# A three-block Perceiver layer: the drain behind the last cross attention written out per engine, with its PSUM chunks placed by a table

## What was changed

Steps 16 to 20 are no longer run through `even` and `odd`. Each engine has a written list of its operations for them instead, so that the order is chosen for each engine alone. A table gives every PSUM chunk of the drain its place in one of the eight banks and its turn there; the chunks of the drain are no longer bound to their stage's own banks. GpSimd has the split of h (p14 and p15) ahead of all scatters. ScalarE has all eight `l_exp` before the GELUs of p12 to p15, and the GELUs of p12 to p15 no longer load the table of Exp behind them. Matmuls that only keep TensorE busy are fewer and elsewhere. The arithmetic, the batches of the routing and the expert block are as they were. The sync engine's loads wait on the same chunks, at their new places.

```diff
--- before.py
+++ after.py
-BATCH_OF_STEP = {NG: 0, NG + 2: 1, NG + 4: 2}
-SCATTERED_IN_STEP = {NG: (0, 3), NG + 1: (3, 8), NG + 2: (8, 13), NG + 4: (13, 15)}
...
+        return self.late.get((name, self.index(g))) or self.place[self.key(name, g)]
+
+    def count(self, name, g, bank, use):
+        return use if (name, self.index(g)) in self.late else self.turn(g) * self.uses[bank] + (self.before[bank] + use)
...
-    R = Banks(0, 1, [("rank", n) for n in range(len(BATCHES))], XF.after(NG // 2))
-    E = Banks(0, 8, [(n, r) for r in range(RING) for n in ("z", "hA", "hB", "y")],
-              {**XF.after(NG // 2), **XB.after(NG // 2), **LF.after(NG // 2), **LB.after(NG // 2), **F.after(NG // 2),
-               **R.after(1)})
+    R = Banks(0, 0, [], 0)
+    p11, p12, p13, p14, p15 = DRAINED = tuple(Pair(n // 2, n % 2) for n in range(NG - LAGS[-1], NG))
+
+
+    drain = {
+        0: [(R, ("rank", 0), 0), (XB, "out", p15), (LB, "out", p12), (LB, ("heads", 3), p13),
+            (F, "h", p12), (F, "gate", p11), (F, "w2", p15), (F, "gate", p14), (F, "zr", p15)],
...
+    counts = {**XF.after(NG // 2)}
+    for stage, name, g in itertools.chain(*drain.values()):
+        if stage is not R:
+            bank, count = stage.at(name, g)
+            counts[bank] = min(count, counts.get(bank, count))
+    for bank, chunks in drain.items():
+        for stage, name, g in chunks:
+            stage.late[name, stage.index(g)] = bank, counts[bank]
+            counts[bank] += 1
+    E = Banks(0, 8, [(n, r) for r in range(RING) for n in ("z", "hA", "hB", "y")], counts)
...
-            for s in range(last, NG + LAGS[-1]):
+                even(Pair(h, 0), Pair(h - 1, 1), Pair(h - 2, 1), Pair(h - 2, 0), Pair(h - 3, 1), Pair(h, 1))
+                odd(Pair(h, 1), Pair(h, 0), Pair(h - 1, 0), Pair(h - 2, 1), Pair(h - 2, 0), Pair(h + 1, 0))
+            for s in range(last, NG):
...
+            def keep_busy(n, stage, name, g):
+
+                bank, _ = chunk(stage, name, g)
                 for _ in range(n):
-                    mm(ps[bank][:, 0:P], ident[:], ident[:], start=True, stop=True)
+                    mm(bank[:, 0:P], ident[:], ident[:], start=True, stop=True)
...
-            keep_busy(6)
-            rank(len(BATCHES) - 1)
-            keep_busy(24)
+            x_pv(p15, 0)
+            f_inputs(p11)
+            x_pv(p15, 1)
+            x_pv(p15, 2)
+            l_av(p12, 0)
+            rank(0)
+            x_pv(p15, 3)
+            turn(p15, XB, o_x, 0)
+            l_av(p12, 1)
+            l_values(p13, 0)
+            turn(p15, XB, o_x, 1)
+            f_up(p11)
+            l_values(p13, 1)
+            turn(p12, LB, o_l, 0)
+            out_projection(p15, XB, ot_x, wo_x)
+            turn(p12, LB, o_l, 1)
+            l_scores(p13)
+            out_projection(p12, LB, ot_l, wo_l)
+            l_inputs(p14)
+            l_av(p13, 0)
+            l_av(p13, 1)
+            l_qk(p14, 0)
+            l_qk(p14, 1)
+            l_qk(p14, 2)
+            turn(p13, LB, o_l, 0)
+            f_down(p11)
+            turn(p13, LB, o_l, 1)
+            l_qk(p14, 3)
+            l_qk(p14, 4)
+            l_qk(p14, 5)
+            f_inputs(p12)
+            out_projection(p13, LB, ot_l, wo_l)
+            l_qk(p14, 6)
+            l_qk(p14, 7)
+            l_values(p14, 0)
+            f_up(p12)
+            l_values(p14, 1)
+            r_inputs(p11)
+            l_scores(p14)
+            f_inputs(p13)
+            r_gate(p11)
+            keep_busy(2, LB, ("heads", 0), p14)
+            l_av(p14, 0)
+            l_av(p14, 1)
+            f_down(p12)
+            l_values(p15, 0)
+            l_values(p15, 1)
+            turn(p14, LB, o_l, 0)
+            turn(p14, LB, o_l, 1)
+            l_scores(p15)
+            out_projection(p14, LB, ot_l, wo_l)
+            l_av(p15, 0)
+            f_up(p13)
+            l_av(p15, 1)
+            r_inputs(p12)
+            f_down(p13)
+            f_inputs(p14)
+            turn(p15, LB, o_l, 0)
+            turn(p15, LB, o_l, 1)
+            f_up(p14)
+            out_projection(p15, LB, ot_l, wo_l)
+            r_gate(p12)
+            r_inputs(p13)
+            f_down(p14)
+            keep_busy(6, F, "h", p15)
+            f_inputs(p15)
+            r_gate(p13)
+            f_up(p15)
+            rank(1)
+            r_inputs(p14)
+            f_down(p15)
+            r_gate(p14)
+            keep_busy(7, R, ("rank", 2), 0)
+            rank(2)
+            r_inputs(p15)
+            r_gate(p15)
+            keep_busy(7, R, ("rank", 3), 0)
+            rank(3)
+            keep_busy(24, E, ("hB", 0), 0)
...
+            def f_gelu(g, exp_follows=True):
...
+                if exp_follows:
+                    nc.scalar.activation(exp_of_zero[:], zero[:], ACT.Exp).then_inc(table_in, 1)
+                    act.wait_ge(table_in, g.n + 1)
...
+            l_values(p13, 0)
+            x_turned(p15, 1)
+            x_turned(p15, 0)
+            l_turned(p12, 0)
+            l_values(p13, 1)
+            l_turned(p12, 1)
+            f_gelu(p11, exp_follows=True)
+            l_exp(p14, 0)
+            l_exp(p14, 1)
+            l_turned(p13, 0)
+            l_exp(p14, 2)
+            l_turned(p13, 1)
+            l_exp(p14, 3)
+            l_exp(p14, 4)
+            l_exp(p14, 5)
+            l_exp(p14, 6)
+            l_exp(p14, 7)
+            l_values(p14, 0)
+            l_values(p14, 1)
+            f_gelu(p12, exp_follows=False)
+            l_values(p15, 0)
+            l_turned(p14, 0)
+            l_turned(p14, 1)
+            l_values(p15, 1)
+            f_gelu(p13, exp_follows=False)
+            l_turned(p15, 0)
+            l_turned(p15, 1)
+            f_gelu(p14, exp_follows=False)
+            f_gelu(p15, exp_follows=False)
...
-            route_choose(len(BATCHES) - 1)
-            route_slots(len(BATCHES) - 1)
+            divide_heads(p15, XB, 0, o_x, of_x)
+            route_choose(0)
+            divide_heads(p15, XB, 1, o_x, of_x)
+            affine_out(p11, F, "h", f_t, 6)
+            divide_heads(p15, XB, 2, o_x, of_x)
+            divide_heads(p12, LB, 0, o_l, of_l, 1e-6)
+            divide_heads(p15, XB, 3, o_x, of_x)
+            divide_heads(p12, LB, 2, o_l, of_l, 1e-6)
+            divide_heads(p12, LB, 1, o_l, of_l, 1e-6)
+            divide_heads(p12, LB, 3, o_l, of_l, 1e-6)
+            route_slots(0)
+            x_finish(p15)
+            l_mask(p13, 1)
+            x_normalise(p15)
+            l_mask(p13, 0)
+            affine_out(p14, LF, "h", h_t, 4)
+            l_finish(p12)
+            divide_heads(p13, LB, 0, o_l, of_l, 1e-6)
+            divide_heads(p13, LB, 2, o_l, of_l, 1e-6)
+            divide_heads(p13, LB, 1, o_l, of_l, 1e-6)
+            divide_heads(p13, LB, 3, o_l, of_l, 1e-6)
+            l_phi(p14, 0)
+            l_normalise(p12)
+            l_phi(p14, 1)
+            f_finish(p11)
+            l_phi(p14, 2)
+            l_phi(p14, 3)
+            affine_out(p12, F, "h", f_t, 6)
+            r_normalise(p11)
+            l_phi(p14, 4)
+            l_phi(p14, 5)
+            l_finish(p13)
+            l_phi(p14, 6)
+            l_phi(p14, 7)
+            r_turned(p11)
+            l_normalise(p13)
+            l_mask(p14, 0)
+            l_mask(p14, 1)
+            divide_heads(p14, LB, 0, o_l, of_l, 1e-6)
+            divide_heads(p14, LB, 2, o_l, of_l, 1e-6)
+            divide_heads(p14, LB, 1, o_l, of_l, 1e-6)
+            divide_heads(p14, LB, 3, o_l, of_l, 1e-6)
+            f_finish(p12)
+            affine_out(p13, F, "h", f_t, 6)
+            l_mask(p15, 1)
+            l_mask(p15, 0)
+            r_normalise(p12)
+            l_finish(p14)
+            divide_heads(p15, LB, 0, o_l, of_l, 1e-6)
+            divide_heads(p15, LB, 2, o_l, of_l, 1e-6)
+            divide_heads(p15, LB, 1, o_l, of_l, 1e-6)
+            l_normalise(p14)
+            divide_heads(p15, LB, 3, o_l, of_l, 1e-6)
+            affine_out(p14, F, "h", f_t, 6)
+            f_finish(p13)
+            r_logits(p11)
+            r_turned(p12)
+            r_normalise(p13)
+            l_finish(p15)
+            r_logits(p12)
+            f_finish(p14)
+            l_normalise(p15)
+            r_turned(p13)
+            affine_out(p15, F, "h", f_t, 6)
+            route_choose(1)
+            r_logits(p13)
+            r_normalise(p14)
+            route_slots(1)
+            r_turned(p14)
+            f_finish(p15)
+            r_logits(p14)
+            route_choose(2)
+            r_normalise(p15)
+            r_turned(p15)
+            route_slots(2)
+            r_logits(p15)
+            route_choose(3)
+            route_slots(3)
...
-            scatter((NT - 1, NT))
+            add_bo(p15)
+            rstd_of_x1(p15)
+            l_split(p14)
+            rstd_of_z(p12)
+            rstd_of_r(p11)
+            add_b2(p12)
+            rstd_of_z(p13)
+            scatter((0, 2))
+            rstd_of_r(p12)
+            add_b2(p13)
```

(111 more changed lines are left out.)

3 lines of the change are left out of this document (removed).

## The program it belongs to

```python
def xattn(latents, context, ...):              # 16 heads of 64
    q = (layernorm(latents) @ Wq); k, v = split(layernorm(context) @ Wkv)
    attn = softmax(clip(einsum('bhnd,bhsd->bhns', q, k) * D ** -0.5, -11, 11))
    return einsum('bhns,bhsd->bhnd', attn, v) @ Wo + bo

def attn(x, ...):                              # phi(x) = elu(x @ proj) + 1
    h = ln(x, g1, beta1)
    q, k, v = phi(h @ wq), phi(h @ wk), h @ wv
    # over the 64 tokens in order: kv += k v^T, ksum += k
    out = (q . kv) / (q . ksum + 1e-6)
    x = x + out @ wo
    return x + gelu(ln(x, g2, beta2) @ w1 + b1) @ w2 + b2

def ffn(x, ...):
    top = argmax(x @ gate_w + gate_b + expert_bias)        # one expert per token
    return relu(x @ w1[top] + b1[top]) @ w2[top] + b2[top]

x = x + xattn(layernorm(x), context, ...)
x = x + attn(layernorm(x), ...)
x = x + ffn(layernorm(x), ...)
```

## Baseline

| | |
|---|---|
| time, median of 3 runs | 581.31 us (579.17 to 582.33) |
| profiled execution | 581.15 us, its span 579.4 us |
| TensorE (PE) busy | 522.8 us, 90% of the span |
| VectorE (DVE) busy | 393.9 us, 68% |
| ScalarE (ACT) busy | 345.5 us, 60% |
| GpSimd (POOL) busy | 130.6 us, 23% |

### Profiler output for the unedited kernel

One profiled execution on the slowest core, in us unless ns is written; L12 is line 12 of the kernel. 1 busy time (PEld: TensorE's weight loads), 2 busy tenths in 40 slices (PEclk: granted clock), 3 DMA queues, 4 the chain that ended last, 5 costly groups with the idle time before them and its releaser, 6 DMA issues.

```text
span 579.4 us, 17345 instructions
## 1 busy us (share of the span) xinstructions
PE 522.8 (90%) x6140; PEld 462.4 (80%) x6140; DVE 393.9 (68%) x1319; ACT 345.5 (60%) x644; POOL 130.6 (23%) x210
## 2 busy tenths in 40 slices
PE   6578999999999999999999999999995677787995
PEld 5475778888898989898988989898974566687995
DVE  2256666867887697678778876976677256453673
ACT  1336558548775965796487759756951654313652
POOL 4100302211212121212112121212002142221454
PEclk9779999999999999999999999999998789997998
DMA  8902202202201120202022011200015014103330
GB/s 240 313 23 84 83 1 83 85 1 85 83 3 42 44 83 0 82 8 74 0 82 82 0 40 42 83 2 2 1 39 146 28 39 164 38 29 79 102 94 15
DMA packets 37486, 36.54 MB, mean 63 GB/s; under 512 B 2514, under 2 KB 33545, under 8 KB 37432
## 3 DMA queue, kind: packets, MB, share of 16 engines
q1 hardware_dynamic: 35712, 32.49, 18.9%
q0 software_dynamic: 1632, 3.30, 2.0%
q10 hardware_dynamic: 88, 0.03, 0.0%
HBM read 15.81 MB, written 20.46 MB: 63 GB/s over the span
## 4 chain that ended last, share of the span: by engine, by line
PE 78%; DVE 6%; issue 5%; SPq 4%; ACT 3%; DMA 2%; POOL 2%; POOLq 0%; DVEq 0%
PE bank L511 14%; PE bank L513 11%; PE bank L512 11%; PE bank L580 9%; PE bank L562 7%; PE bank L571 5%; PE bank L796 4%; PE bank L634 3%; PE bank L803 3%; PE bank L618 3%; PE bank L645 2%; PE bank L652 2%; PE bank L505 2%; DMA ctx_in<-in_ctx_dram 2%; SPq L369 1%
## 5 line engine op out<-in xcount | busy, mean ns | idle before, releaser
L886 ACT ACTIVATE t_hi<-bank 128x512 fp32r<-128x512 f32 x64 | 37.7, 598 | 57.6 <-PE bank L513 56.3
L1149 DVE SCALAR_TENSOR_TENSOR qk_t<-bank,l_parts 128x512 f32<-128x512 f32 x64 | 43.6, 687 | 32.0 <-ACT l_parts L921 31.5
L1142 DVE TENSOR_TENSOR t_lo<-bank,t_hi 128x512 fp32r<-128x512 f32 x64 | 43.0, 688 | 20.1 <-ACT t_hi L886 19.2
L917 ACT ACTIVATE l_parts<-bank 128x512 f32<-128x512 f32 x64 | 38.1, 596 | 28.3 <-PE bank L513 26.8
L1158 DVE TENSOR_SCALAR clipped<-bank 128x512 f32<-128x512 f32 x64 | 43.8, 684 | 16.1 <-PE bank L513 15.4
L875 ACT ACTIVATE x_parts<-bank 128x512 f32<-128x512 f32 x64 | 37.2, 593 | 25.3 <-PE bank L513 25.3
L511 PE MATMUL bank<-lat_hi,absorbed_lo 128*128 128x256 f32 x128 | 40.8, 318 | 8.3 <-DVE t_lo L1142 6.0
L511 PE MATMUL bank<-h_hi,qk_phi_lo 128*128 128x256 f32 x128 | 39.1, 306 | 8.1 <-POOL h_lo L1512 7.8
L562 PE MATMUL bank<-x_parts 128*64 128x65 f32 x1024 | 43.9, 227 | 2.6 <-DVE o_x L1176 2.5
L1487 POOL TENSOR_TENSOR rstd_r<-var_r,minus_half 128x1 f32<-128x1 f32 x16 | 8.9, 559 | 165.3 <-DVE var_r L1067 165.3
L562 PEld LDWEIGHTS bank<-x_parts 128*64 128x64 f32 x1024 | 35.0, 137 | 11.8 <-DVE o_x L1176 3.7
(11 more groups left out here) (216 smaller groups left out, 1492.9 us busy)
## 6 DMA issues: line engine op xcount, KB each, us to landing
slots_dram<-empty_record SPq DMA_DIRECT2D x16, 1028.0 KB, 5.9
ctx_in<-in_ctx_dram SPq DMA_DIRECT2D x16, 128.0 KB, 2.2
qk_t<-in_L_ffn_w_dram SPq DMA_DIRECT2D x1, 2048.0 KB, 8.2
l_parts<-slots_dram SPq DMA_DIRECT2D x23, 64.5 KB
o_l<-slots_dram SPq DMA_DIRECT2D x23, 64.0 KB, 1.9
records<-in_x_dram SPq DMA_DIRECT2D x1, 896.0 KB, 9.6
qk_t<-in_L_xattn_Wq_dram SPq DMA_DIRECT2D x1, 512.0 KB, 7.0
qk_t<-in_L_xattn_Wkv_dram SPq DMA_DIRECT2D x1, 512.0 KB, 8.7
```

The costliest lines, as they stand in the source:

```text
L917: nc.scalar.activation(neg_relu[:, k % 2, :], bank[:], ACT.Relu, scale=-1.0).then_inc(relu_ready, 1)
L1142: V.tensor_tensor(t_lo[:, 2 * k:2 * k + 2, :], bank[:].rearrange("p (m t) -> p m t", m=2), t_hi[:, 2 * k:2 * k + 2, :].bitcast(F32), ALU.s ...
L1149: V.scalar_tensor_tensor(out=qk_t[:, 2 * k:2 * k + 2, :].rearrange("p a b -> p (a b)"), in0=bank[:], scalar=0.0, in1=phi_exp[:, k % 2, :], ...
```

## Timing with the edit

The kernel now needs 4.6% less time.

The kernel takes 554.0 us, the median of 4 runs (553.25 to 555.22), against 580.73 us for the kernel before, now also the median of 4, 26.7 us less. The ratio is 0.9538, with a 95% interval of 0.9509 to 0.9566. The profiled execution has a span of 553.4 us, 26.0 us under that of before.

The account below looks back on a forecast made before the run. Behind about 428 us it took the drain as bound by one dependent chain of the last two pairs and older operations ahead of it, no engine full. 10 + 6 + 7 = 23 us off gave 558 us, range 551 to 568.

Parts of the forecast that it names:

- The bound: Drain behind about 428 us: no engine full; one dependent chain of the last two pairs, and older operations ahead, set the time.
- Up to the first query product: First piece of the drain, h ready at 443.21 to first product at 452.38: 10 us off by splitting h earlier.
- the split of h behind three scatters: GpSimd issued three scatters ahead of the split; PE stood 7.81 us for h_lo; the new order splits h first.
- From there to the scores of p14: Second piece of the drain, 452.38 to 471.52, 19.1 us: expected about 13 us, so 6 us off.
- a GELU moved out of the way: ScalarE's eight chunks: a GELU with table loads of 1.28 us leaves them; with free banks, 6 us off.
- older work on VectorE: Second piece of the drain: VectorE's interleaved older work keeps the gain at 6 us instead of 11.
- From there to the last ranking: Third piece of the drain, 471.52 to 515.96, 44.4 us, many short steps whose lengths stay: about 7 us off.
- The reload behind each GELU: Third piece, ScalarE: the Exp table is no longer reloaded behind each GELU; part of the 7 us, no size of its own.
- The slack of the banks: Third piece: slack of the stage banks goes; part of the 7 us, no size of its own.
- Fillers: Third piece, TensorE: filler matmuls shrink; part of the 7 us, no size of its own.
- The expert block behind the last ranking: Work after the last ranking: only starts earlier, with no gain counted for it.
- The counter-case: Drain: written lists block each other, PE's clock falls in gaps, all gains are given back, about 584 us; slower 0.03.

## Review

### Why the prediction was right, and where a term was not

The prediction was 558 us, 551 to 568, and 554.0 us were measured. The main cause: the written orders and the free choice of banks shorten the drain together, by 26.7 us of 580.7, and neither does it alone. With the written orders and the stages' own banks for cross attention, linear attention and its heads the kernel took 571.8 us (ratio 0.9828, about 10 us); with the old orders and chunks going round all eight banks it took 578.7 us (0.9969, about 2 us); with both, 554.0 us (0.9538). Adding the first two leaves some 15 us that only the two together gave, with these tables: no other sharing was tried with the old orders.

The prediction cut the drain at three instructions of TensorE: the first query product (h of p14 and p15 times the query weights), the scores of p14 in the linear attention, and the last ranking of tokens among the experts. It took 10, 6 and 7 us off the three stretches; 9.9, 6.3 and 8.9 were measured.

**The bound was named rightly.** The prediction said that no engine is full behind 428 us and that one chain of dependent work of the last two pairs, held up by older work in fixed orders, sets the end. The traces agree: the span fell by 26.0 us, of which 25.2 lie ahead of the last ranking, while PE, VectorE and GpSimd do almost the same work (VectorE 393.9 us busy before, 393.7 after). After the change TensorE is 83% to 97% busy in the stretches of 10 us from 430 to 490 us, so it has little room left there.

**Up to the first query product: 10 us expected, 9.9 measured (452.38 to 442.47).** The cause was said to be the split of h behind three scatters and behind the first batch's slots. Moving these two alone, in the kernel before, cut the way from the transposes of h to the first product from 9.2 us to 2.5, and the kernel to 576.1 us (ratio 0.9912). The remaining 3.2 us are transposes that come earlier (443.21 to 439.99), and they need the free banks too: with the written orders and the stages' own banks the transposes came at 442.68 and the first product at 447.52. So the two named causes are real, but they are worth 6.7 us and could not have given 10, as the whole way in which they stood was 9.2 us. The rest came from earlier transposes, in which the banks, not named for this stretch, have a part; that the term fits to 0.1 us is luck.

**From there to the scores of p14: 6 us expected, 6.3 measured (19.1 to 12.8 us).** The prediction gave it to a GELU moved out of the way and to free banks. Neither is enough alone. With the old orders and any bank the GELU with its two table loads still stood among ScalarE's eight chunks (3.9 us), and the stretch stayed at 19.1 us. With the written orders, which move it out, the stretch was 20.9 us with two banks for the query products, 15.3 us with five and 12.8 us with the table of the change. Part of the 20.9 may be the clock, which was granted at 0.50 from 446 to 456 us in that run. The GELU moved alone was not tried. With free banks ScalarE hardly idles in the eight chunks of two passes: it takes 10.4 us for them and two copies, near the 9.8 us that the durations of one chunk gave for the passes alone. What keeps the stretch above 11 us was said to be older work on VectorE; in the trace the scores wait last, 0.70 us, for ScalarE's copy of p14's values behind the eight chunks.

**From there to the last ranking: 7 us expected, 8.9 measured (44.4 to 35.5 us), but mostly for another reason.** Three reasons were given: no reload of the Exp table, no slack of the stages' banks, shorter filler matmuls (matmuls that only keep TensorE busy).

The reload behind each GELU was counted as time saved, and this step missed. The reloads are gone, 1.28 us each, but in the old trace hardly any of that was on the path. The first of them there, with the turn of p14's heads (the transposes of the divided heads) on PE:

```profile
480.50 1.28 ACT L931 ACT_TABLE_LOAD   x1
...
482.03 0.60 ACT L904 ACTIVATE ot_l<-bank 128x512 f32<-128x512 f32 x1
```

```profile
481.20 0.66 PE L571 MATMUL bank<-ident,o_l 128*128 128x128 f32 x4
```

The copy behind it came at 482.03, and the turn that it reads had only just ended, at 481.86. Behind the second reload it is the same (495.84 and 495.74), and nothing of the drain follows the third. The Trainium skill, "ScalarE: Activation LUTs", section "What ACT_TABLE_LOAD costs", says that a load takes about 1283 ns and that a drain of about 1380 ns comes on top. The trace agrees with the load (1.28 us), not with the drain, and the measurement decides here: the first GELU pass at 457.89 starts 1.30 us after the load began at 456.59, and ScalarE's pass before had ended at 456.58. What a reload alone costs was not tried in a run.

The slack of the banks did go: with the written orders and the stages' own banks the stretch was 39.2 us, 3.7 more than with the table of the change. Of that, 4.4 us lie between the scores of p14 and those of p15 (11.9 and 7.5 us), and 0.7 came back behind them.

Fillers were said to shrink. In the chain that ended last they take more after the change than before, 3.19 us, right ahead of the ranking of p13 and p14:

```profile
483.62 3.19 PE bank L714 x14
486.81 0.24 PE bank L723 x2
```

They did not cost all of it: VectorE had the choice of experts that this ranking needs ready at 485.60, and the ranking began at 486.60, so at most 1.0 us. Before, the fillers in this chain took 1.56 us (495.74 to 497.31). The view of the old chain names no cause from 503.78 to 510.74, so what fillers cost before in all is open, and no run left them out.

What shortened most was not named for this stretch: the way from the scores of p15 to the turn of its heads. Before:

```profile
480.08 1.10 PE L618 MATMUL bank<-qk_t 64*64 64x64 f32 x64
...
495.08 0.66 PE L571 MATMUL bank<-ident,o_l 128*128 128x128 f32 x4 [1.06 <-DVE o_l L1176]
```

And after:

```profile
462.80 1.16 PE L666 MATMUL bank<-qk_t 64*64 64x64 f32 x64
...
470.00 1.17 PE L619 MATMUL bank<-ident,o_l 128*128 128x128 f32 x8
```

The old orders took 15.0 us for it, the new ones 7.2. With the new orders and the stages' own banks it was 8.1 us (480.35 to 488.49), with the old orders and any bank 14.1 (478.73 to 492.86), so here the order does it: in the old one, the values of p15, the ranking of p11 and p12, and the gate and inputs of other pairs stood between. From that turn to the last ranking nothing was gained, 20.9 us before and 20.8 after. That the term of 7 us came near 8.9 is partly luck.

**The rest.** The expert block behind the last ranking was said only to start earlier: 63.4 us before, 62.6 after. The counter-case, written lists that block each other, did not happen with the table that came with them. It happened in part as soon as the table was another: with heads and feed-forward sharing a bank the stretch to the last ranking was 45.2 us, as long as before the change, and the granted clock was 0.50 behind some of TensorE's waits (478 to 484 us). A higher clock by itself is not the gain: fillers in two long waits of the old kernel lifted it from 0.70 to 1.00 in one stretch (another fell from 1.00 to 0.83), and the kernel took 580.6 us. Under the new orders the clock differs from table to table (1.00 in every stretch of 10 us from 430 to 480 us with the table of the change, 0.69 and 0.80 in two of them with the stages' own banks), and how much of the gain runs through it stays open.

### What to carry to other kernels

Price an order of operations and a placement of buffers together. Here each engine works through its list in order, so each shared bank ties two operations to each other, and the same written orders brought 10 us with one bank table and 26.7 us with another. For the sum, cut the traces at the same few instructions and forecast each stretch; and count an operation as saved time only if its engine was the one that others waited for.

The Trainium skill, "PSUM — Partial Sum Buffer", section "Specifications (TRN2)", states eight banks of 2 KiB per partition. The kernels here use these eight; which work may use which of them was worth about 2 us under the old orders and, by the ratios, some 17 us under the new.

### What was not expected of the hardware

After the change TensorE's clock falls once more, late in the drain, in the view by stretch of 2 us (first the length, then the busy time of PE; the granted clock is the third number from the right):

```profile
474.00:476.00 2.00, 1.75 (x15) 1.56 (x16) 1.49 (x7) 0.00 (x0) 1.14 (x2) 1.00 0.28 88
476.00:478.00 2.00, 1.56 (x13) 1.25 (x11) 1.50 (x7) 0.00 (x0) 0.81 (x2) 1.00 0.00 0
478.00:480.00 2.00, 1.65 (x12) 1.49 (x12) 1.83 (x11) 0.69 (x3) 1.70 (x2) 1.00 0.20 70
480.00:482.00 2.00, 1.71 (x7) 1.58 (x8) 1.69 (x12) 0.45 (x2) 1.51 (x4) 0.65 0.19 66
482.00:484.00 2.00, 1.62 (x8) 1.32 (x7) 0.98 (x4) 0.00 (x0) 0.96 (x1) 0.50 0.38 132
484.00:486.00 2.00, 2.00 (x12) 2.00 (x11) 1.76 (x11) 0.00 (x0) 1.36 (x2) 0.50 0.00 0
```

From 482 to 486 us it is at the lower of its two levels, 1.2 GHz (0.50), although PE counts as 78% to 88% busy in each of the three stretches from 474 to 480 us, ahead of the fall. At that level 14 filler records take 3.33 us; the 14 at 488.87, with the clock at 1.00, take 1.83. So matmuls that are to keep the clock up can be the ones that pay for its fall; what the run would take without these seven fillers was not tried.
